# SyncE's part of the experts' loop of an AdaLN block with attention and a top-4 mixture of experts, written as straight code

## The chip, the cores and the metric

The kernel runs on one core of one Trainium2 chip. The metric is the device time of a run in microseconds. The engines are TensorE (PE in the profile, its weight loads PEld), VectorE (DVE), ScalarE (ACT), GpSimd (POOL) and SyncE (SP). SyncE computes nothing here: it waits, works out addresses in its registers and issues DMAs. The profile leaves its register, branch, wait and issue instructions out of busy time, but lists them as SPq.

## What is computed

x is [4, 1024, 256] in float32. A modulation of six rows per batch is made from c and wmod. Attention with 16 heads and 4 key and value heads follows, then the part that matters here:

```python
h = _layernorm(x, axis=-1) * (1 + cb) + sb
x = x + gb * _L0_ffn_ref(h, router_w, gate_w, up_w, down_w)
# in _L0_ffn_ref: 32 experts, width 96, four per token
probs = jax.nn.softmax((x @ router_w.T).astype(jnp.float32), axis=-1)
rw, sel = jax.lax.top_k(probs, TOP_K)
rw = rw / jnp.sum(rw, axis=-1, keepdims=True)
# per expert e
w_tok = jnp.sum(jnp.where(sel == e, rw, 0.0), axis=-1)
h = jax.nn.silu(x @ gw.T) * (x @ uw.T)
acc = acc + w_tok[:, None] * (h @ dw.T)
```

## The kernel before

`attention` (lines 304 to 1127) does the norms, the attention, the router and the sorting of tokens by expert. GpSimd scatters every row of h four times into `h_slots` in DRAM, one region per expert (semaphores `sent`, four of them), and the place of its result into `idtab` (`scattered`). Two tables in SBUF come out of the sorting: `offtab`, the first slot of each of M = 160 tiles of 128 rows, and `etab`, the expert of each tile, four to a word.

`experts` (from line 1353) then works through the 160 tiles, and this is the stage that the change touches. It has one instruction stream per engine, bound by semaphores:

- SyncE, per tile m: load the tile's offset from `offtab` into a register (L1413); wait until TensorE has turned the tile eight before (x_turned, L1415), since there are FU = 8 buffers xg; gather the tile's 128 rows of h into xg (L1420); wait until the y of the tile 16 before has been scattered (y_sent, L1425), since there are LU = 16 buffers of ids; load the tile's 128 destinations into ids (L1426).
- TensorE, per step: two transposes of xg of tile m (L1477), gate and up products of tile m-1 (L1486), the transpose of the activated rows of tile m-2 (L1494), the down product of tile m-3 (L1501). For the expert's number it loads a word of `etab` now and then (`expert`, L1465 and around): three words for eight tiles.
- ScalarE copies xg's transpose (L1514), takes Silu (L1518), copies the second transpose (L1524). VectorE multiplies (L1551) and copies y into one of NH = 4 buffers `hrow` (L1557), once the scatter that last read it is done.
- GpSimd scatters y to `ydram` at the places in ids (L1444).

All five streams are written by `stepped` (L1395 to 1406): tiles 0 to 15 as straight code with Python integers, tiles 16 to 159 as a hardware loop over g, whose body is 16 tiles long, with indices and wait values computed in registers from g, and then the lag steps of the engines that have them. The loop is at L1403. In SyncE's step the calls of `sp.sem_inc(sp_go, 1)` stand behind each wait on a computed value; nothing waits for `sp_go`.

Behind its last tile SyncE loads gb and x_all (four loads of 1 MB, L1428 and L1430), waits for all y_sent (L1432), and loads 32 pieces yg of `ydram` (L1436). ScalarE, VectorE (L1565) and GpSimd weigh, sum and add them to x_all, and ScalarE stores the output.

Of the kernel before, what the change touches and what calls it, by code (L numbers as in the profile page):

```python
# [13 lines left out]
P = 128  # L14
B, N, D = 4, 1024, 256
H, KV, DH = 16, 4, 128
G = H // KV
T = N // P
# [12 lines left out]
E, TOPK, FI = 32, 4, 96  # L31
# [4 lines left out]
SLOTS = E * REGION + E * P  # L36
NH = 4
# [3 lines left out]
FU = 8  # L41
LU = 2 * FU
# [1296 lines left out]
def moe(nc, x1, rows_dram, idtab, h_slots, ydram, out, w4_all, etab, offtab, room_split, room_plain, room_probs, ident_sb, hrow, sent, scattered):  # L1339

    with ExitStack() as ctx:
        def sb(name, shape, dt=F32):
            return ctx.enter_context(nc.sbuf_tensor(name, shape, dt))

        banks = [ctx.enter_context(nc.psum_tensor(f"bank{i}", [P, 512], F32)) for i in range(8)]
        wgu = [room.rearrange("p (e c) -> p e c", e=E) for room in (room_split[:, 0:GU].bitcast(F32), room_plain[:])]
        wd = room_probs[:].rearrange("p (e d) -> p e d", e=E)
        experts(nc, banks, idtab, h_slots, ydram, wgu, wd, etab, offtab, ident_sb, x1, rows_dram, out, w4_all, hrow, sent, scattered)


def experts(nc, banks, idtab, h_slots, ydram, wgu, wd, etab, offtab, ident_sb, x1, rows_dram, out, w4_all, hrow, sent, scattered):

    with ExitStack() as ctx:
        sb = lambda name, shape, dt=F32: ctx.enter_context(nc.sbuf_tensor(name, shape, dt))
        sem = lambda name: ctx.enter_context(nc.semaphore(name))
# [9 lines left out]
        y_sent = [sem(f"y_sent{u}") for u in range(NH)]  # L1365
# [11 lines left out]
        stored = sem("out_stored")  # L1377
        send_go = sem("send_go")
        gated = sem("out_gated")
        sp_go = sem("sp_go")  # L1380
        x_turned = sem("x_turned")
        x_copied = sem("x_copied")
        gu_done = sem("gu_done")
# [6 lines left out]
        M = NSLOT_TILES  # L1390
# [7 lines left out]
        def stepped(eng, step, lag=0):  # L1398


            for m in range(LU):
                step(m, m % LU, True)
            with eng.Fori(1, M // LU) as g:  # L1403
                for k in range(LU):
                    step(g * LU + k, k, False)
            for m in range(M, M + lag):
                step(m, m % LU, True)

        @block.sync
        def _(sp):  # L1410
            def step(m, r, edge):
                u = r % FU
                off = sp.value_load(offtab[0:1, bass.ds(m, 1)], min_val=0, max_val=SLOTS - P)  # L1413
                if not edge or m >= FU:
                    sp.wait_ge(x_turned, m - FU + 1)  # L1415
                    sp.sem_inc(sp_go, 1)  # L1416
                if edge and m == 0:
                    for n in range(NH):
                        sp.wait_ge(sent[n], 16 * TOPK * B * T // NH)
                sp.dma_start(xg[u][:], h_slots[bass.ds(off, P), :]).then_inc(gathered[u], 16)  # L1420
                if edge and m == 0:
                    sp.wait_ge(scattered, 16 * B * T * TOPK)
                if not edge:
                    sp.wait_ge(y_sent[r % NH], (m - r) * (16 // NH) - 16 * (LU // NH - 1 - r // NH))
                    sp.sem_inc(sp_go, 1)  # L1425
                sp.dma_start(ids[r][:], idtab[bass.ds(off, P), :]).then_inc(id_loaded[r], 16)  # L1426
            stepped(sp, step)
            sp.dma_start(gb[:].rearrange("p b d -> p (b d)"), rows_dram[0:1].rearrange("a b d -> a (b d)").broadcast_to([P, B * D])).then_inc(gb_loaded, 16)  # L1428
            for b in range(B):
                sp.dma_start(x_all[:, b * T:(b + 1) * T], x1[b:b + 1].rearrange("o (t p) d -> p (o t) d", p=P)).then_inc(x1_loaded[b], 16)  # L1430
            for n in range(NH):
                sp.wait_ge(y_sent[n], 16 * (M // NH))  # L1432
            for t in range(B * T):
                if t >= CU:
                    sp.wait_ge(summed, (t - CU + 1) * (TOPK - 1))
                sp.dma_start(yg[:, t % CU], y_rows[t]).then_inc(y_loaded[t % CU], 16)  # L1436
# [221 lines left out]
```

## Time and profile before

| | us |
|---|---|
| median of 3 runs | 2285.68 (2284.91 to 2287.98) |
| the profiled execution | 2284.62 |
| its span | 2282.8 |
| its mean granted clock of TensorE | 0.949 |
| busy in the span: PE, PEld | 1984.7, 1660.8 |
| busy in the span: DVE, ACT, POOL | 1487.0, 1230.2, 1256.8 |

The first 1877 us are preparation, attention and sorting. SyncE's first gather of the experts is issued at 1878.37, the last at 2187.31, and the weighted sum runs from about 2205 to the end. All times of the trace are microseconds from the span's start. A wait is put down to what ended it. Gathers and transposes are numbered by tile here by counting them from the first: there is one gather and one pair of transposes per tile.

### The profile page before, as it was taken

The page shows a single profiled execution, that of the slowest core. Times are in us where ns is not written, and L with a number is a line of the kernel's source. Part 1 is how long each engine was busy: PE and PEld are TensorE (multiplying, and loading weights), DVE is VectorE, ACT ScalarE, POOL GpSimd, SP SyncE. Part 2 cuts the span into 40 slices and gives each one's busy share as a digit, 9 for nine tenths or more (in the row PEclk, how much of TensorE's full clock was granted, in tenths as well). Part 3 has the DMA queues.
Part 4 walks back from the last instruction along what each step waited for, and adds up shares of the span by engine and source line. Part 5 has one row for each costly group of instructions (what it writes and reads, how often), then busy time and mean ns, then how long its engine had stood idle before and what let it go on. Part 6 is the DMA issues. An engine that isn't in the chain of part 4 may idle for free. (4 is left out here: it accounts for less than half of the span.)

```text
span 2282.8 us, 41320 instructions
## 1 busy us (share of the span) xinstructions
PE 1984.7 (87%) x12005; PEld 1660.8 (73%) x12006; DVE 1487.0 (65%) x2952; ACT 1230.2 (54%) x2923; POOL 1256.8 (55%) x1416
## 2 busy tenths in 40 slices
PE   4289999999999999999999999999999818888830
PEld 3178888888888888888888888888888607666620
DVE  4157767688777777886777688777777723333348
ACT  1255665676565657665555676565656504434321
POOL 0262433388863426888433488853436754544547
PEclk8579999999999999999999999999999959999975
DMA  8821212142312213331212132312213324444487
GB/s 302 291 80 31 72 29 70 33 123 70 102 31 68 68 31 91 93 116 34 70 24 74 30 118 70 93 29 65 79 24 116 118 69 129 136 136 131 135 282 234
DMA packets 141814, 222.48 MB, mean 97 GB/s; under 512 B 44548, under 2 KB 99844, under 8 KB 136328
## 3 DMA queue, kind: packets, MB, share of 16 engines
q1 hardware_dynamic: 111208, 166.74, 25.0%
q0 software_dynamic: 17920, 37.84, 4.7%
q10 hardware_dynamic: 12512, 15.73, 2.0%
q8 instruction: 91, 1.49, 0.3%
q14 instruction: 83, 0.68, 0.1%
HBM read 113.19 MB, written 68.80 MB: 80 GB/s over the span
## 5 line engine op out<-in xcount | busy, mean ns | idle before, releaser
L749 ACT ACTIVATE room_probs<-banks,negmax 128x896 f32<-128x896 f32 (+7 forms) x512 | 380.4, 745 | 204.3 <-DVE negmax L864 202.6
L1018 POOL TENSOR_TENSOR room_plain<-room_plain 128x512 f32<-128x512 f32 x160 | 206.5, 1290 | 501.5 <-DMA room_plain<-room_plain 501.2
L870 DVE TENSOR_TENSOR pt<-banks,pt 128x512 fp32r<-128x512 f32 x576 | 388.2, 685 | 137.9 <-ACT pt L757 134.6
L757 ACT CAST pt<-banks 128x512 fp32r<-128x512 f32 x576 | 331.7, 589 | 193.9 <-PE o_ps L568 111.2
L864 DVE TENSOR_REDUCE negmax<-banks 128x1 f32<-128x896 f32 (+7 forms) x512 | 379.2, 752 | 83.0 <-PE banks L623 78.0
L632 PE MATMUL banks<-ident_sb,room_probs 128*128 128x128 f32 x2304 | 310.7, 273 | 3.8 <-DVE ysum L898 3.3
L566 PE MATMUL banks<-kbuf,qbuf 128*128 128x512 f32 (+3 forms) x768 | 281.6, 367 | 15.1 <-POOL qbuf L1031 11.2
L632 PEld LDWEIGHTS banks<-ident_sb,room_probs 128*128 128x128 f32 x2304 | 264.4, 141 | 31.1 <-DVE ysum L898 4.2
L566 PE MATMUL o_ps<-pt,vbuf 128*128 128x512 f32 x576 | 255.9, 444 | 15.9 <-DVE pt L870 14.4
L568 PE MATMUL banks<-kbuf,qbuf 128*128 128x512 f32 (+3 forms) x768 | 265.6, 346 | 0.0
L567 PE MATMUL banks<-kbuf,qbuf 128*128 128x512 f32 (+3 forms) x768 | 265.3, 345 | 0.0
L1444 POOL DMA_INDIRECT ydram<-hrow,ids x160 | 153.4, 959 | 177.9 <-DVE hrow L1557 144.5
L898 DVE SCALAR_TENSOR_TENSOR ysum<-banks,rrow,ysum 128x256 f32<-128x256 f32 x480 | 231.1, 481 | 25.6 <-PE banks L568 4.3
L568 PE MATMUL o_ps<-pt,vbuf 128*128 128x512 f32 x576 | 226.4, 393 | 0.0
L567 PE MATMUL o_ps<-pt,vbuf 128*128 128x512 f32 x576 | 226.1, 393 | 0.0
L566 PE MATMUL banks<-room_split 128*128 128x512 f32 (+1 forms) x576 | 209.9, 364 | 4.9 <-POOL room_split L1065 4.9
L1025 POOL TENSOR_TENSOR rot<-rot,room_plain 128x512 f32<-128x512 f32 x160 | 206.2, 1289 | 14.0 <-issue 0.6
L568 PE MATMUL banks<-room_split 128*128 128x512 f32 (+1 forms) x576 | 199.4, 346 | 0.0
L567 PE MATMUL banks<-room_split 128*128 128x512 f32 (+1 forms) x576 | 198.9, 345 | 0.0
L1031 POOL TENSOR_TENSOR qbuf<-rot,qbuf 128x512 fp32r<-128x512 f32 x128 | 165.2, 1291 | 57.2 <-ACT qbuf L740 56.8
L1551 DVE TENSOR_TENSOR act_out<-bank,sig 128x96 f32<-128x96 f32 x160 | 41.2, 258 | 230.8 <-ACT sig L1518 216.4
L566 PEld LDWEIGHTS banks<-kbuf,qbuf 128*128 128x128 f32 x768 | 146.7, 191 | 41.2 <-POOL qbuf L1031 14.3
(176 smaller groups left out, 4369.3 us busy)
## 6 DMA issues: line engine op xcount, KB each, us to landing
room_plain<-room_plain SPq DMA_DIRECT2D x320, 128.0 KB
room_split<-wsplit SPq DMA_DIRECT2D x15, 1536.0 KB, 6.6
xg<-h_slots SPq DMA_DIRECT2D x160, 128.0 KB, 2.1
yg<-ydram SPq DMA_DIRECT2D x32, 512.0 KB, 5.5
wobuf<-wosplit SPq DMA_DIRECT2D x15, 1024.0 KB, 8.8
h_slots<-hrow ACTq DMA_DIRECT2D x2, 4096.0 KB, 24.0
room_plain<-in_L_attn_x_dram SPq DMA_DIRECT2D x8, 512.0 KB, 4.6
xagain<-in_L_attn_x_dram SPq DMA_DIRECT2D x32, 128.0 KB, 2.1
```

The source lines that it names most:

```text
L566: pe.matmul(out, a(0), w(0), start=start, stop=False)
L567: pe.matmul(out, a(0), w(1), start=False, stop=False)
L568: return pe.matmul(out, a(1), w(0), start=False, stop=stop)
L632: last = pe.transpose(into[:, h * P:(h + 1) * P], turned_from(n, h, j * P, (j + 1) * P), ident_sb[:])
L749: act.activation(turned_from(n, h, 0, w), scored(s, 0, w), ACT.Exp, bias=negmax[:, s % 8:s % 8 + 1], scale=1.0, accum_out=lsum[:, n % 4, h ...
L757: act.copy(pt[:, a % 2, 0, :], bank("turn", n, j)).then_inc(pthi_done, 1)
L864: dve.tensor_reduce(negmax[:, s % 8:s % 8 + 1], scored(s, 0, w), AX_X, ALU.max, negate=True).then_inc(max_done, 1)
L870: dve.tensor_tensor(pt[:, a % 2, 1, :], bank("turn", n, j), f32(pt[:, a % 2, 0, :]), ALU.subtract).then_inc(pt_emptied, 1)
L898: dve.scalar_tensor_tensor(out=t, in0=y, scalar=r, in1=t, op0=ALU.mult, op1=ALU.add).then_inc(sum_done, 1)
L1018: pool.tensor_tensor(swapped[:, r % 2, :], swapped[:, r % 2, :], sin_sb[:, c * CW:(c + 1) * CW], ALU.mult).then_inc(sin_done, 1)
L1025: pool.tensor_tensor(rot[:, r % 2, :], rot[:, r % 2, :], swapped[:, r % 2, :], ALU.add).then_inc(rot_done, 1)
L1031: pool.tensor_tensor(rot_dest(p, unit, 1), rot[:, r % 2, :], f32(rot_dest(p, unit, 0)), ALU.subtract).then_inc(rotlo_done, 1)
```

## The change

SyncE's stream no longer uses `stepped`. It is a Python loop over all 160 tiles, so straight code: the index of the offset's load is a constant, and so are the values that the two waits compare with. `sp_go` and its increments are gone. The waits for `sent` and `scattered`, which stood ahead of the first gather and ahead of the first ids load, now both stand ahead of tile 0, and ahead of its offset's load. The order of the DMAs, their sizes, the buffers and what is waited for are otherwise as before; the other four engines keep `stepped` and their loops.

```diff
-        sp_go = sem("sp_go")
...
         @block.sync
         def _(sp):
-            def step(m, r, edge):
-                u = r % FU
-                off = sp.value_load(offtab[0:1, bass.ds(m, 1)], min_val=0, max_val=SLOTS - P)
-                if not edge or m >= FU:
+            for n in range(NH):
+                sp.wait_ge(sent[n], 16 * TOPK * B * T // NH)
+            sp.wait_ge(scattered, 16 * B * T * TOPK)
+            for m in range(M):
+                u, r = m % FU, m % LU
+                off = sp.value_load(offtab[0:1, m:m + 1], min_val=0, max_val=SLOTS - P)
+                if m >= FU:
                     sp.wait_ge(x_turned, m - FU + 1)
-                    sp.sem_inc(sp_go, 1)
-                if edge and m == 0:
-                    for n in range(NH):
-                        sp.wait_ge(sent[n], 16 * TOPK * B * T // NH)
                 sp.dma_start(xg[u][:], h_slots[bass.ds(off, P), :]).then_inc(gathered[u], 16)
-                if edge and m == 0:
-                    sp.wait_ge(scattered, 16 * B * T * TOPK)
-                if not edge:
-                    sp.wait_ge(y_sent[r % NH], (m - r) * (16 // NH) - 16 * (LU // NH - 1 - r // NH))
-                    sp.sem_inc(sp_go, 1)
+                if m >= LU:
+                    sp.wait_ge(y_sent[r % NH], 16 * ((m - LU) // NH + 1))
                 sp.dma_start(ids[r][:], idtab[bass.ds(off, P), :]).then_inc(id_loaded[r], 16)
-            stepped(sp, step)
```

## Rows read from the trace of the kernel before

**Rows 1.** Busy time by stretch; columns: us, PE, PEld, DVE, ACT, POOL, clock, DMA.

```profile
2032.00:2063.00 31.00, 26.17 (x144) 19.94 (x144) 10.25 (x33) 12.31 (x48) 15.34 (x16) 1.00 0.45 134
...
2205.00:2283.00 78.00, 0.00 (x0) 0.00 (x0) 65.08 (x96) 15.17 (x32) 53.31 (x64) 0.50 0.78 273
```

**Rows 2.** Chain of work that ended last, 1929.5 to 2190, shares of it by line.

```profile
by line: issue 26.7%; SPq L1413 23.7%; SPq L1420 18.2%; SPq L1426 18.1%; DMA ydram<-hrow,ids 4.0%; PE bank L1486 3.3%; DMA xg<-h_slots 1.7%; PE bank L1501 1.7%; PE bank L1477 1.1%; SPq L1425 0.8%; SPq L1416 0.8%; SPq L1415 0.8%; SPq L1403 0
```

**Rows 3.** Waits from 1960 to 2180: who for what, total us, times, longest.

```profile
PEld bank L1486 <- issue: 46.2, 81, 1.1
...
PEld bank L1477 <- DMA xg<-h_slots: 16.0, 45, 0.7
```

**Rows 4.** SyncE's DMA issues in order of time; columns: start, length, what.

```profile
1878.37 0.38 SPq L1420 DMA_DIRECT2D xg<-h_slots  x1
...
1883.81 1.49 SPq L1426 DMA_DIRECT2D ids<-idtab  x1
...
1887.65 0.34 SPq L1420 DMA_DIRECT2D xg<-h_slots  x1
...
1889.25 0.34 SPq L1420 DMA_DIRECT2D xg<-h_slots  x1
...
1905.26 0.33 SPq L1420 DMA_DIRECT2D xg<-h_slots  x1
...
1939.67 0.34 SPq L1420 DMA_DIRECT2D xg<-h_slots  x1
...
2117.09 0.33 SPq L1420 DMA_DIRECT2D xg<-h_slots  x1
...
2118.91 0.33 SPq L1420 DMA_DIRECT2D xg<-h_slots  x1
...
2187.31 0.34 SPq L1420 DMA_DIRECT2D xg<-h_slots  x1
```

**Rows 5.** SyncE's register and branch instructions, 1878 to 2190 (shortest/median/longest ns), and one load.

```profile
L1413 SPq FUSED_REGOPS  x294: 51/152/161, 1879.7 to 2186.8; - x147
...
L1413 SPq TENSOR_LOAD <-offtab x159: 262/270/660, 1879.3 to 2186.5; - x159
...
L1403 SPq COMPARE_BRANCH  x9: 40/45/58, 1938.3 to 2188.3; - x9
...
2098.35 0.54 SPq L1413
```

**Rows 6.** DMA queues, 1878 to 1907: the packets of queue 14.

```profile
q14 instruction: 1, 0.01, 0.1%
```

**Rows 7.** TensorE's transposes of xg in order of time: tiles 24, 25, 31 to 33, 159.

```profile
1928.57 0.38 PE L1477 MATMUL bank<-ident_sb,xg 128*128 128x128 f32 x2
1930.68 0.38 PE L1477 MATMUL bank<-ident_sb,xg 128*128 128x128 f32 x2
...
1940.58 0.38 PE L1477 MATMUL bank<-ident_sb,xg 128*128 128x128 f32 x2
1942.00 0.38 PE L1477 MATMUL bank<-ident_sb,xg 128*128 128x128 f32 x2
1944.39 0.39 PE L1477 MATMUL bank<-ident_sb,xg 128*128 128x128 f32 x2
...
2189.54 0.38 PE L1477 MATMUL bank<-ident_sb,xg 128*128 128x128 f32 x2
```

**Rows 8.** The end of the experts, from timeline and chain, and one scatter in the loop.

```profile
2112.67 2.97 DMA ydram<-hrow,ids
...
2188.82 8.07 SPq L1430 DMA_DIRECT2D x_all<-x  x4
...
2189.54 7.34 DMA ydram<-hrow,ids
...
2193.62 1.13 PE L1501 MATMUL bank<-room_probs,at 96*128 x4
...
2205.26 3.61 DMA yg<-ydram
```

## The prediction

> **What bounds the kernel now.** I read the stages first: one window of the experts' loop beside the one behind it [rows 1]. From 2032 to 2063 us TensorE is busy 26.17 of 31 us, at the full clock, and GpSimd 15.34, so no engine is full. From 2205 us on TensorE does nothing and VectorE works 65 of 78 us: that last stage is out of the change's reach. Then the chain of work over the loop [rows 2]: its largest named parts are three lines of SyncE, the offset's load (L1413) and the two DMA issues (L1420, L1426); the 26.7% called issue is the small register steps between them. Then who waits for whom [rows 3]: TensorE's weight loads stand 16.0 us, 45 times, before the transposes for the landing of xg, though eight buffers of xg exist. So the gathers are not far ahead, they arrive just in time, and SyncE paces the experts. Last, SyncE's own issues in order of time [rows 4]. Tile 32 is gathered at 1939.67, tile 159 at 2187.31: 247.64 us for 127 tiles, 1.950 each. The waits cost SyncE next to nothing there: neighbouring tiles at 2117.09 and 2118.91 lie 1.82 apart, and that is two DMA issues of 0.33, the load's 0.27 [rows 5] and register work.
>
> **The change, part by part.** *The tile's steps on SyncE.* The first 16 tiles are straight code with constant indices already, so the trace has the new form. 1887.65 to 1889.25 is 1.60 us a tile, against 1.82 for the quickest in the loop [rows 4]; the 0.22 are the computed index of the load and the computed values of the two waits, which show as extra register instructions (L1413 has 294 of them for 147 loads, two each, of 51 to 161 ns) [rows 5]. The new tile has two waits where that one had none. A wait that is already met must fold into a neighbour or stand for itself at under 0.05; I add 0.02 for both, bounds 0 and 0.10. Base: 1.62.
>
> *Loads that take longer.* The median load is 0.27, the longest 0.66 [rows 5]. Some in each round of 16 take about 0.53 instead, as the one of 0.54 at 2098.35 [rows 5]; counted at three or four, that is 0.06 a tile. Nothing in the change removes them. That makes 1.68.
>
> *The branch.* One compare-and-branch of 0.04 with its register steps goes per 16 tiles [rows 5], so some hundredths a tile; they are within the 1.950 already.
>
> *Code.* 144 more tiles of instructions must be brought in. Over the first 16 tiles, in which SyncE is in straight code, one packet of queue 14 carries instructions, of 0.01 MB [rows 6]. The stretch has stalls that the 1.60 leaves out: an ids issue of 1.49 us at 1883.81 instead of 0.33, and others. With all of them, 1878.37 to 1905.26 is 26.89 us for 15 tiles, 1.793 each [rows 4]. Part of that comes from other engines, which bring in their own code in the same stretch and not later. So code costs between 0 and 0.19 a tile; I take 0.05. SyncE alone then needs 1.73 a tile, bounds 1.62 and 1.85.
>
> The Trainium skill (Runtime: NRT & Kernel Launch, Instruction fetch mechanics) says that a sequencer streams its code in blocks through a DMA queue of its own while it executes, so that crossing a block is mostly hidden, and that a taken branch out of the blocks held forces a fetch. By its first half code would cost nothing and SyncE would need 1.68, by which the forecast stays as it is, since TensorE is then the bound all the more. Its second half would make the loop itself dear; the branch at the back edge takes 0.058 us at the most [rows 5], so that is not seen here.
>
> *What is late next: TensorE.* Its loop is not changed. When data is there a tile takes 1.42 us (1940.58 to 1942.00), but a tile in which it loads a word of expert numbers takes more (1942.00 to 1944.39 is 2.39) [rows 7]. Three words are loaded for every eight tiles; these are the gaps before L1486 that the waits call issue, 46.2 us over 220 [rows 3]. An average comes from the one stretch in which TensorE had fallen behind and never waited for data: from 1928.57 (tile 24) to 1942.00 (tile 32) [rows 7], 13.43 us for eight tiles, 1.68. The back edge of its loop, every 16 tiles, adds about 0.25 (2.39 for tile 32 against 2.11 for the like tile 24), so 1.70. The same tiles by their medians in the steady loop, with 1.42 for those that now wait, sum to 27.9 for 16, 1.75. I take 1.72. SyncE may run eight tiles ahead, so single stalls of it are hidden, and only an average over TensorE's would show.
>
> *Sum.* First transposes of tile 32 at 1942.00, of tile 159 at 2189.54 [rows 7], so 247.5 us for 127 tiles. At 1.72 it is 218.4: 29.1 us less. Before tile 32 TensorE is mostly its own bound, as the stretch just read shows, so I let only 1 us go there.
>
> *The end of the experts.* Behind the last tile SyncE issues gb and four loads of x_all, 8.07 us of issuing from 2188.82 [rows 8]. They collide with the last scatters of y, one of which takes 7.34 us, where 2.97 is seen in the loop [rows 8]. From the last transposes (2189.54) to the first yg load (2205.26) it is 15.7 us. The last products end at 2194.75; a copy, a scatter's issue and 2.97 of landing would end at about 2199.5. With SyncE eight tiles ahead x_all is loaded beside the last tiles of TensorE, and 5.7 are to be had at the end. The scatters beside it are slower then: each y buffer is used every fourth tile, and 7.34 with some 1.8 us around it (a copy, the issue of 0.96, which is 15.34 / 16 of [rows 1], and two hops; an estimate) for four tiles is 2.3 a tile for five or six tiles, some 3 us back. Net 3 less, bounds 6 less and 1 more.
>
> *The waits moved.* The waits for `sent` and `scattered` now stand ahead of the first load, and the gather of tile 0 is queued behind `scattered` too, and with it TensorE. SyncE comes to them at 1877, and the first gather leaves at 1878.37 with no standing wait: nothing, within 0.2. The y_sent wait of a tile holds its ids load and the next gather behind it. It asks for a scatter 16 tiles back, whose product TensorE makes 13 back, so it has some two tiles' room even with SyncE eight ahead: nothing as long as a scatter lands in about 3 us.
>
> 2284.6 (the profiled execution: span 2282.8 and 1.8 around it) - 29.1 - 1 - 3 = 2251.5. The median of the runs shown is 1.1 above that execution; I say 2252.
>
> **The rivals.** *SyncE stays the bound.* For it: its 1.73 and TensorE's 1.72 are a tie within their bounds, and the only straight stretch measured ran at 1.79. At 1.793 the last gather leaves at 1878.4 + 159 x 1.793 = 2163.5, 23.8 earlier than now; the end keeps its collision, since SyncE is not ahead: 2261. At 1.85 it leaves at 2172.5: 2270. Against it: much of that stretch's loss falls together with other engines' start. *Code loading makes it slower.* Place: every block of SyncE's straight code. Price: SyncE must average over 1.98 to lose more than 0.2% (159 x 0.03 is 4.8 us); that is a stall of 1.2 us, as at 1883.81, in every fourth tile on top of 1.68. At a stall of 1.5 in every fourth it is 2.05: 159 x (2.05 - 1.94) = 17 us, 2302. Against it: three stalls in 16 tiles, of which one was that long. *The scatters take over.* At 1.72 a tile the DMA engines are busier by an eighth; once a scatter lands later than 4 x 1.72 - 1.8 = 5.1 us, the four y buffers pace VectorE and so TensorE. At 5.9 it is 1.92 a tile, 2280, no change. Against it: 2.97 in the loop [rows 8], with the DMA engines under half busy. *It does nothing*, because the computed values were not what SyncE spent its time on: the 0.22 measured between the two forms speaks against it; about 2283.
>
> **How the numbers follow.** TensorE's pace or a near tie 0.58 (2243 to 2258: 1.70 to 1.75 a tile, the end 6 to 0 less); SyncE still the bound 0.30 (2256 to 2270); the scatters or no effect 0.06 (2275 to 2288); slower by code 0.05, and 0.01 for lesser gains between. The range 2244 to 2269 leaves out the last cases and thin ends of the first two. Within 0.2%, 4.6 us, is about what a measurement of this kernel can tell from no change. Faster by more than that 0.90, same 0.05, slower 0.05.
>
> **What would show it.** In the profile after: SyncE's gathers 1.6 to 1.75 apart where it doesn't wait, and x_turned waits that stand, since TensorE is the bound; the idle time of TensorE's weight loads on xg near 0; transposes 1.70 to 1.75 apart on average over tiles 32 to 159; instruction packets of queue 14 all through the experts, with SyncE's stalls beside them; x_all issued before TensorE's last tiles, and the last scatter nearer 3 us. Gathers at 1.8 with TensorE still waiting for xg would be the first rival; gathers about 2 us apart with long issues the second; VectorE waiting for y_sent the third.

## The result, and the profile after

The kernel after takes 2250.56 us in the median of 4 runs (2248.46 to 2255.59), the kernel before 2286.83 beside it. The ratio is 0.984, with a 95% interval from 0.982 to 0.986: 1.6% faster, 36 us, where 2252 was forecast from 2285.7. The profiled execution took 2248.46, its span is 2246.6.

SyncE's gathers in order of time, after (start, length, what): tile 32, four neighbours, and tile 159; they answer to [rows 4].

```profile
1933.62 0.34 SPq L1418 DMA_DIRECT2D xg<-h_slots  x1
...
2099.19 0.33 SPq L1418 DMA_DIRECT2D xg<-h_slots  x1
2100.83 0.33 SPq L1418 DMA_DIRECT2D xg<-h_slots  x1
2102.43 0.33 SPq L1418 DMA_DIRECT2D xg<-h_slots  x1
2104.03 0.33 SPq L1418 DMA_DIRECT2D xg<-h_slots  x1
...
2149.59 0.33 SPq L1418 DMA_DIRECT2D xg<-h_slots  x1
```

127 tiles now take 215.97 us, 1.701 each instead of 1.950. A tile without a stall takes 1.60 (2100.83 to 2102.43), with both waits in it.

TensorE's transposes of tiles 32 and 159, after, for [rows 7], and SyncE's issues at the end, for [rows 8]:

```profile
1936.58 0.38 PE L1471 MATMUL bank<-ident_sb,xg 128*128 128x128 f32 x2
...
2152.33 0.38 PE L1471 MATMUL bank<-ident_sb,xg 128*128 128x128 f32 x2
```

```profile
2150.96 10.48 SPq L1424 DMA_DIRECT2D x_all<-x  x4
2168.84 1.28 SPq L1430 DMA_DIRECT2D yg<-ydram  x3
```

The 36.2 us between the spans are these. Tile 32 is turned at 1936.58 instead of 1942.00: 5.4. Tiles 32 to 159 take 215.75 instead of 247.54: 31.8. From the last transposes to the first yg load it is 16.5 instead of 15.7: 0.8 back. From there to the end it is 77.8 instead of 77.5.

SyncE's own instructions in the experts, after, by line (ns, shortest/median/longest), for [rows 5], then the packets of queue 14 from 1960 to 2120:

```profile
L1415 SPq TENSOR_LOAD <-offtab x160: 263/272/716, 1877.9 to 2148.9; - x160
L1415 SPq FUSED_REGOPS  x160: 152/152/186, 1878.4 to 2149.2; - x160
L1415 SPq SEQ_ASSERT  x160: 18/18/37, 1878.6 to 2149.4; - x160
```

```profile
q14 instruction: 7, 0.06, 0.1%
```

There is one group of register steps per load now, not two. The lines of the two waits (L1417, L1420) have no instruction of their own at all, so a wait for a constant must be carried by another instruction. Code arrives all through the stage, some 8 KB every 24 us.

Who waited for whom from 1960 to 2140, after, for [rows 3] (total us, times, longest):

```profile
PEld bank L1480 <- issue: 26.6, 40, 1.2
...
PEld bank L1471 <- DMA xg<-h_slots: 2.2, 5, 0.6
```

```profile
by line: PE bank L1480 34.8%; PE bank L1495 19.7%; issue 10.6%; PE bank L1471 10.6%; PE bank L1488 5.0%; DMA xg<-h_slots 3.4%; ACT xt L1508 3.1%; SPq L1415 2.8%; DMA ydram<-hrow,ids 2.7%; POOL ydram L1438 2.6%; SPq L1421 2.1%; SPq L1418 1.9
```

The second fence is the chain from 1929.5 to 2150, for [rows 2]. Both views read as if TensorE were the bound now: it hardly waits for xg, and the chain runs through its lines. Yet SyncE's pace (1.701) and TensorE's (1.699) are the same, and SyncE never gets more than about two tiles ahead, so its wait for x_turned never stands. This trace can't say who leads. The first experiment does.

### The profile page after: what moved, and what is told of

Same layout as the page of the kernel before. It is cut to its first block and busy times, and to the rows that moved or that the text cites. A ratio compares the mean times of both kernels' runs of the same rounds, so it can differ in the third digit from the quotient of the medians.

```text
span 2246.6 us, 40770 instructions
## 1 busy us (share of the span) xinstructions
PE 1964.1 (87%) x12005; PEld 1661.2 (74%) x12006; DVE 1486.3 (66%) x2952; ACT 1230.2 (55%) x2923; POOL 1256.7 (56%) x1416
## 3 DMA queue, kind: packets, MB, share of 16 engines
q8 instruction: 91, 1.49, 0.3%
## 5 line engine op out<-in xcount | busy, mean ns | idle before, releaser
L858 DVE TENSOR_TENSOR rot<-banks,room_plain 128x512 f32<-128x512 f32 x160 | 110.2, 689 | 103.5 <-ACT room_plain L732 95.5
```

## The experiments

Times are medians of 4 runs of each kernel, ratios are to the kernel before on the same chip with 95% intervals. Pace is the mean distance of the transposes of tiles 32 to 159; the end is from the last transposes to the first yg load. The kernel before took 2282.5 to 2284.8 us beside these runs and 2286.8 beside the kernel after, so a distance to the kernel after is given as two numbers where it matters: between the medians, and between the gains over each one's own kernel before.

### Less work on SyncE alone

```diff
-                off = sp.value_load(offtab[0:1, m:m + 1], min_val=0, max_val=SLOTS - P)
+                off = sp.value_load(offtab[0:1, m:m + 1])
```

> The kernel after, with SyncE's offset load without its bounds (no assert and less register work behind it), so that SyncE needs less for a tile and nothing else changes. In the trace of after SyncE's gathers are 1.70 us apart over tiles 32 to 159, and TensorE's transposes too, so the two can't be told apart there. Theory (TensorE is the bound at 1.70, SyncE equal to it by chance): SyncE runs ahead until it waits for x_turned, TensorE stays at 1.66 to 1.70 a tile, the time within 5 us of after (2246 to 2251). Rival (SyncE still paces): SyncE's tile falls by about 0.2 us and TensorE follows to whatever is its own pace; if that is 1.6 or less, 14 us or more are gained (2236 or less).

Measured: 2227.26 us, 0.976 (0.974 to 0.977), another 19 to 23 us below the kernel after. The assert and the 152 ns of register steps behind each load are gone. SyncE's gathers and TensorE's transposes of this run:

```profile
1902.93 0.33 SPq L1418 DMA_DIRECT2D xg<-h_slots  x1
1904.25 0.35 SPq L1418 DMA_DIRECT2D xg<-h_slots  x1
...
2124.13 0.33 SPq L1418 DMA_DIRECT2D xg<-h_slots  x1
```

```profile
1930.58 0.38 PE L1471 MATMUL bank<-ident_sb,xg 128*128 128x128 f32 x2
...
2136.40 0.38 PE L1471 MATMUL bank<-ident_sb,xg 128*128 128x128 f32 x2
```

SyncE's own waits from 1960 to 2120 (total us, times, longest):

```profile
SPq L1418 <- PE bank L1471: 13.9, 23, 0.9
```

A tile costs SyncE 1.32 without a stall, and it now runs eight tiles ahead: the last gather leaves at 2124.13, 12.3 us before its transposes, and its wait for x_turned, which never stood in the kernel after, stands 23 times. TensorE's pace is 205.82 / 127 = 1.621, and it waits for xg no more. TensorE's instructions are those of the kernel after, so 1.62 is its own pace, below the 1.70 that it ran at there. So in the kernel after SyncE still led. What TensorE lost there doesn't show as waits for xg: from tile 32 to 159 its idle time before L1480, put down to the copy of xt and to issue, is 20.3 us in the kernel after and 12.7 here. That is most of the 9.9 us between the two; why the view puts it there is not shown. The theory on record, TensorE as the bound at 1.70, falls; the rival holds (2236 or less was its figure).

The end falls from 16.5 to 12.6, since x_all is loaded beside the last tiles:

```profile
2126.83 7.27 SPq L1424 DMA_DIRECT2D x_all<-x  x2
...
2149.01 1.28 SPq L1430 DMA_DIRECT2D yg<-ydram  x3
```

### The loop kept, the same edit

```diff
-                off = sp.value_load(offtab[0:1, bass.ds(m, 1)], min_val=0, max_val=SLOTS - P)
+                off = sp.value_load(offtab[0:1, bass.ds(m, 1)])
```

> The kernel before, its loop on SyncE kept, with the bounds of the offset's load left out and nothing else: index, wait values and increments are as before. If SyncE's own time for a tile is all that matters, the edit takes the same 0.2 to 0.28 us from a tile as it does in straight code, so 1.95 falls to 1.67 to 1.75 and the time to 2245 to 2258, as much as the whole change brought. If the loop has a cost of its own that only straight code takes away, less: 2265 or more.

Measured: 2244.73 us, 0.982 (0.981 to 0.984). From the kernel before, one edit in the loop brings 40 us, as much as the whole change or a little more. The two gathers are neighbours in the loop, 1.57 apart; over tiles 32 to 159 (1935.12 to 2151.77) it is 1.706. The trace is of an execution of 2250.18 us, some 5 above the median.

```profile
2109.07 0.33 SPq L1420 DMA_DIRECT2D xg<-h_slots  x1
2110.64 0.33 SPq L1420 DMA_DIRECT2D xg<-h_slots  x1
...
2151.77 0.33 SPq L1420 DMA_DIRECT2D xg<-h_slots  x1
```

What counts is SyncE's time per tile, by whatever step it is cut; being straight code is one way.

### One pass of the loop

```diff
-            stepped(sp, step)
+            for m in range(LU):
+                step(m, m, True)
+            with sp.Fori(0, 1) as g:
+                for k in range(M - LU):
+                    step(g * M + (LU + k), k % LU, False)
```

> The kernel before, with SyncE's loop turned into a loop of one pass whose body holds the 144 tiles 16 to 159: indices and wait values are still computed in registers and the increments of sp_go stay, but there is no back edge any more, and the code is as long as in after or longer. Theory (the computed indices and values are what SyncE spent its time on): gathers still 1.85 to 1.95 apart, 2276 to 2284. Rival (the loop itself, its branch and what is fetched behind it, was the cost): gathers at 1.70, about 2251. Rival (long code stalls SyncE): gathers over 2.0, 2290 or more.

Measured: 2261.00 us, 0.991 (0.989 to 0.993): none of the three. The run doesn't test what it was meant to. SyncE's lines show why:

```profile
L1413 SPq TENSOR_LOAD <-offtab x159: 262/272/655, 1879.3 to 2161.4; - x159
L1413 SPq FUSED_REGOPS  x159: 152/152/159, 1879.6 to 2161.7; - x159
```

```profile
L1416 SPq EVENT_SEMAPHORE  x152: 17/17/17, 1891.1 to 2161.9; - x152
```

One group of register steps per load, as in straight code: with a single pass the index and the wait values had been turned into constants. What is left of the old form is the increments of `sp_go`, each an instruction of its own (L1416 and its like behind the second wait). So the run measures the increments:

```profile
2066.12 0.34 SPq L1420 DMA_DIRECT2D xg<-h_slots  x1
2067.84 0.34 SPq L1420 DMA_DIRECT2D xg<-h_slots  x1
```

1.72 for a tile without a stall against 1.60 after, 0.06 for each of the two. On average it is (2162.14 - 1935.39) / 127 = 1.785 against 1.701, and 10 to 15 us in the time. The rest, 1.950 to 1.785, is what the hardware loop adds: the computed index, the computed wait values and the back edge. Of the change's 36 us 10 to 15 are the increments and 21 to 26 are that. The loop of nine passes without its increments wasn't tried, so their share inside it is inferred from this run.

### TensorE's stream straight too

```diff
-            stepped(pe, step, 3)
+            for m in range(M + 3):
+                step(m, m % LU, True)
```

> The kernel after, with TensorE's stream written straight as well: one word of expert numbers is loaded for every four tiles (40 loads in place of 59) and there is no back edge. SyncE is as in after. Theory (TensorE is the bound): some 0.1 us a tile less on TensorE, partly taken since SyncE needs 1.70 with its stalls; at most 3 us gained, and TensorE's loads wait for xg again. Rival (SyncE paces): no change at all, TensorE waits for xg about as much longer as it got quicker. Second rival: straight code on TensorE brings stalls of its own, since its instructions for a tile are many, and it gets slower, 2255 or more.

Measured: 2254.63 us, 0.987 (0.986 to 0.989), 4 to 8 us above the kernel after, with ratios whose intervals just meet. Neither the gain of the theory nor "no change at all" is what the trace shows. The trace is of an execution of 2260.74 us, 6 above the median, so it shows the harm larger than it is in the median. The pace is 1.768, worse, and TensorE waits for xg again, 14.9 us in 160. SyncE had become slower, though its stream is untouched. Its issues of ids, their lengths by line from 1960 to 2120 (ns), and two of them:

```profile
L1421 SPq DMA_DIRECT2D ids<-idtab x90: 332/333/2064, 1960.8 to 2119.1; - x90
```

```profile
2035.35 2.06 SPq L1421 DMA_DIRECT2D ids<-idtab  x1
...
2054.16 0.84 SPq L1421 DMA_DIRECT2D ids<-idtab  x1
```

Queue 8 has an instruction packet in the window from 2035 to 2038 (0.02 MB), and 10 of them from 1960 to 2120, where the kernel after has none:

```profile
q8 instruction: 1, 0.02, 3.5%
```

In the kernel after, the longest ids issue of those 160 us is 0.35. Each of the 10 packets overlaps an issue of SyncE that takes 0.47 to 2.06, and from tile 32 to 159 the ids issues add up to 51.9 us instead of 42.3, which is all of the 8.5 us that SyncE's gathers take longer. So while TensorE's code is fetched, a DMA issue of SyncE can stand for up to 2 us, and this SyncE had no time to spare; that the fetch holds it is read from the times, which no edit tested alone. The second rival's figure, 2255, is nearly met, but the stalls are SyncE's and not TensorE's.

### Both

```diff
-                off = sp.value_load(offtab[0:1, m:m + 1], min_val=0, max_val=SLOTS - P)
+                off = sp.value_load(offtab[0:1, m:m + 1])
...
-            stepped(pe, step, 3)
+            for m in range(M + 3):
+                step(m, m % LU, True)
```

> The kernel after with SyncE's load without bounds and TensorE's stream straight too. With the bounds kept, straight code on TensorE made it slower: SyncE's ids issues beside a 16 KB packet of queue 8 (TensorE's code) took 0.8 to 2.1 us instead of 0.33, once in about 16 us, and TensorE waited for xg again. Theory (that was the harm, and SyncE had no time to spare for it): here SyncE runs up to eight tiles ahead and swallows the stalls, so TensorE's pace is its own straight pace, 1.61 or a little less with a third fewer word loads; 2220 to 2228. Rival (straight code stalls TensorE itself): TensorE's transposes over 1.65 apart although xg has landed long before, 2232 or more.

Measured: 2206.61 us, 0.966 (0.964 to 0.969), below the expected 2220 to 2228. The stalls are absorbed, and TensorE's own straight pace was guessed too slow:

```profile
1925.76 0.38 PE L1471 MATMUL bank<-ident_sb,xg 128*128 128x128 f32 x2
1927.18 0.38 PE L1471 MATMUL bank<-ident_sb,xg 128*128 128x128 f32 x2
...
2110.65 0.38 PE L1471 MATMUL bank<-ident_sb,xg 128*128 128x128 f32 x2
```

1.456 on average, close to the 1.42 of a tile without any stop: straight code had taken nearly all that the word loads and the back edge cost TensorE, not only a third of the loads. The same edit costs 4 to 8 us where SyncE leads and brings 21 to 23 where SyncE has time.

### x_all earlier

```diff
+                if m % 4 == 0 and 32 <= m < 32 + 4 * B * T:
+                    t = (m - 32) // 4
+                    b = t // T
+                    sp.dma_start(x_all[:, t:t + 1], x1[b:b + 1, t % T * P:(t % T + 1) * P].rearrange("o (t p) d -> p (o t) d", p=P)).then_inc(x1_loaded[b], 16)
...
-            for b in range(B):
-                sp.dma_start(x_all[:, b * T:(b + 1) * T], x1[b:b + 1].rearrange("o (t p) d -> p (o t) d", p=P)).then_inc(x1_loaded[b], 16)
```

GpSimd's wait for each batch of x_all counts all its eight pieces accordingly, here and in the runs below.

> The kernel after, with the four loads of x_all behind the last tile split into 32 loads of one token tile each, one issued behind every fourth tile from tile 32 on. In after the end of the experts (last transposes to first yg load) is still 16.5 us, with a scatter of 8.6 us, and SyncE issues x_all for 10.5 us there. Theory (the collision with x_all costs about 6 us): the end shrinks to about 10 us; SyncE gains 32 issues of 0.33 to 0.4 us plus waits, 11 us over the stage if SyncE paces and 0 to 3 if TensorE does. So 2244 to 2247 by TensorE as the bound, 2250 to 2256 by SyncE as the bound. Rival (the long scatters at the end have another cause): the end stays at 15 us or more.

Measured: 2250.73 us, 0.986 (0.984 to 0.988), the same as the kernel after. The end is 9.5 us instead of 16.5 (2162.78 to the yg load), so the collision with x_all was the cause of its length. The pace rose from 1.699 to 1.769, 9 us over 127 tiles. The 32 issues take 14.0 us of SyncE, 0.44 each; its offset loads take 35.9 us in those tiles instead of 43.0, which gives part of it back, and why they are shorter is open. That the pace gave way at all is a second sign that SyncE led, since the next run has the same transfers beside its tiles and keeps its pace.

```profile
1938.06 0.38 PE L1473 MATMUL bank<-ident_sb,xg 128*128 128x128 f32 x2
...
2162.78 0.38 PE L1473 MATMUL bank<-ident_sb,xg 128*128 128x128 f32 x2
```

The same pieces where SyncE has time, with the load's bounds left out:

```diff
-                off = sp.value_load(offtab[0:1, m:m + 1], min_val=0, max_val=SLOTS - P)
+                off = sp.value_load(offtab[0:1, m:m + 1])
...
+                if m % 4 == 0 and 32 <= m < 32 + 4 * B * T:
...
-            for b in range(B):
```

> The kernel after with SyncE's load without bounds and x_all loaded in 32 pieces, one behind every fourth tile from 32 on. With either alone the end (last transposes to first yg load) went from 16.5 us to 12.6 and to about 9.5. Theory: SyncE has the time for the 32 issues now, TensorE keeps 1.61 a tile, and the end falls to about 9.5 to 10: 2227 less 3, 2222 to 2225. Rival (SyncE's 32 issues of 0.4 us count in full): 12 us back, 2236 or more.

Measured: 2225.36 us, 0.974 (0.972 to 0.975). TensorE keeps 1.618 and the end is 9.5: the issues are hidden, as the theory had it, and the transfers beside the tiles don't slow TensorE at this pace. The 2 us below the run without the pieces are within the intervals.

### All three, by either queue

The pieces on SyncE, from tile 16 on:

```diff
-                off = sp.value_load(offtab[0:1, m:m + 1], min_val=0, max_val=SLOTS - P)
+                off = sp.value_load(offtab[0:1, m:m + 1])
...
+                if m % 4 == 0 and 16 <= m < 16 + 4 * B * T:
...
-            stepped(pe, step, 3)
+            for m in range(M + 3):
+                step(m, m % LU, True)
```

> All of it: SyncE's load without bounds, TensorE's stream straight, x_all in 32 pieces, from tile 16 on. If the effects add up: the time of the run with no bounds and straight TensorE, less some 3 us for the end, about 2218 to 2224. If straight TensorE code is harmful in itself: above the run with no bounds and x_all early.

Measured: 2220.37 us, 0.973 (0.971 to 0.974): within the range given, which had been worked out from too slow a TensorE, and 14 us worse than without the pieces. The end is 9.2 instead of 17.1, but the pace is 1.576 instead of 1.456, 15 us. At 1.46 a tile SyncE has nothing to spare again: among these tiles 28 of the pieces are issued, in 14.4 us, and its gathers from tile 32 to 159 take 200.2 us instead of 185.7.

The pieces on ScalarE's queue, two in each of its 16 straight tiles, the other two edits as before:

```diff
...
+                if edge and m < LU:
+                    for t in range(2 * m, 2 * m + 2):
+                        b = t // T
+                        act.dma_start(x_all[:, t:t + 1], x1[b:b + 1, t % T * P:(t % T + 1) * P].rearrange("o (t p) d -> p (o t) d", p=P)).then_inc(x1_loaded[b], 16)
```

> SyncE's load without bounds and TensorE's stream straight, as in the run that gave 2206.6, and x_all loaded in 32 pieces by ScalarE's queue, two in each of the tiles 0 to 15, so that none of the issues is SyncE's. With all three edits and the pieces on SyncE it was 2220.4, though the end had shrunk from 17.1 to 9.2 us: SyncE's gathers went from 1.45 to 1.57 us a tile and TensorE's transposes from 1.46 to 1.58. Theory (the 32 issues counted in full since SyncE is the bound again at that pace): here transposes stay at 1.46, the end is some 9 to 10 us, and the time is 2197 to 2202, if the first 16 tiles lose no more than 2 us to the 4 MB. Rival (the load of x_all beside the tiles is what slows them, by whatever queue): the tiles 0 to 31 take several us more and the time is 2206 or more.

Measured: 2204.65 us, 0.964 (0.962 to 0.966), not told apart from 2206.61 by the intervals. Transposes of tiles 0, 16, 32 and 159 and the first yg load:

```profile
1883.11 0.69 PE L1469 MATMUL bank<-ident_sb,xg 128*128 128x128 f32 x2 [27.89 <-DMA xg<-h_slots]
...
1912.37 0.38 PE L1469 MATMUL bank<-ident_sb,xg 128*128 128x128 f32 x2
...
1935.54 0.38 PE L1469 MATMUL bank<-ident_sb,xg 128*128 128x128 f32 x2
...
2118.82 0.38 PE L1469 MATMUL bank<-ident_sb,xg 128*128 128x128 f32 x2
```

```profile
2128.00 1.27 SPq L1428 DMA_DIRECT2D yg<-ydram  x3
```

The pace is 1.443 and the end 9.2. This run alone can't tell issues from transfers, since its pieces are loaded before tile 16 is done and not beside tiles 32 to 159; that the issues were what hurt in the run before is read from their 14.4 us there. But tiles 0 to 16 took 29.3 us against 24.8 without the pieces (1878.09 to 1902.90): beside a 4 MB load they lose 4.5 of the 8 us that the end gains. Both theories of the expectation have a part. The best kernels of the study are this one and the one before the pieces, 3.5% below the kernel before.

## Why the prediction came out as it did

- *What bounds the kernel now* was right: SyncE, by its own steps per tile. The edit of the load in the unchanged loop shows it (40 us).
- *The tile's steps.* 1.60 for the new form held to the hundredth. The 0.02 for the two waits was not needed: they fold into their neighbours, which was one of the two ways named. That the 0.22 were "the computed index of the load and the computed values of the two waits" was incomplete: 0.12 of it are the two increments of `sp_go`, which the step didn't price, though the straight tiles from 8 on had one each, and take 1.65 in the trace before.
- *Loads that take longer, and code.* 0.06 and 0.05 were put on the quickest tile, and the trace shows 1.701 - 1.60 = 0.10 for both together. The 0.06 counted three or four slow loads in 16 tiles where the trace before has 18 over 0.45 us in 127, some 0.04 a tile; after, the loads' mean is 0.338 against a median of 0.272, so 0.07 of the 0.10 are loads. SyncE's 1.73 was 0.03 too much, all in all.
- *What is late next: TensorE* is the step that failed. 1.72 was forecast as its own pace, bounds 1.70 to 1.75, and it is 1.62. The stretch of eight tiles it was read from [rows 7], 13.43 us, seemed a stretch of TensorE alone, since data was waiting. The same tiles, 24 to 32, take 12.74 in the run without bounds, and so do later ones in the same place of the loop (72 to 80). The stretch did hold one wait for xg, 0.3 us before the transposes at 1938.80; what the other 0.4 were is open. The upper bound, the medians of the steady loop, held starvation in them. The 0.25 for the back edge, read from one tile, was about right: eight tiles with it take some 0.3 more (13.02 against 12.74).
- So of the two cases the rival *SyncE stays the bound* (0.30) came true, and not the forecast's case (0.58): the paces are no near tie but 0.08 apart, 10 us over the tiles. The time lies below the rival's own range (2256 to 2270). Its price of 2261 was made with SyncE at 1.793, the average of the straight stretch with every stall in it. At the 1.73 of the prediction's own sum it would have been 2251. The forecast was hit because two paces that lay 0.01 apart in it give nearly the same time, and not because its mechanism was right. Its terms missed both ways too: the tiles gave 31.8 for 29.1 and the start 5.4 for 1, while the end took 0.8 where it was to give 3. That this sums to 36 against 33 is luck.
- *Before tile 32* 1 us was allowed and 5.4 came. The prediction took TensorE for its own bound there, but 5.1 of the 5.4 lie between tiles 16 and 24, where TensorE waits in the kernel before. The gather of tile 21, issued at 1917.78, lets it stand for 1.76 us, and behind that the granted clock falls. The transposes of tile 21, then the window behind them with its clock of 0.54 (nearly all at the lower level, 1.2 GHz):

```profile
1921.54 0.44 PE L1477 MATMUL bank<-ident_sb,xg 128*128 128x128 f32 x2 [1.76 <-DMA xg<-h_slots]
```

```profile
1922.70:1925.90 3.20, 3.13 (x11) 2.73 (x11) 0.68 (x2) 0.55 (x3) 0.00 (x0) 0.54 0.39 110
```

  Tiles 21 to 23 took 9.5 us by that. In the kernel after the clock is 1.00 in the same window and they take 5.3. The prediction's rows begin at tile 24, behind this. Only one execution of each kernel has a trace, so how often it happens is not shown.
- *The end*: 3 less was forecast, with SyncE eight tiles ahead. It was not ahead, and the end got 0.8 longer. Where it is ahead, in the run without bounds, the end is 12.6 against 15.7: the size, 3, was right under its condition. That a collision with x_all makes it long is shown by the runs with early pieces (9.5).
- *The waits moved* cost nothing to speak of: the first gather left at 1878.89 instead of 1878.37, 0.5 later where 0.2 was allowed, but in the other runs it leaves anywhere from 1875.67 to 1881.11.
- *Slower by code, the scatters, no effect* did not come. The stall of 1.49 us at 1883.81, from which the code rival took its price, stands beside a 16 KB packet of queue 8 that starts at 1883.90: TensorE's code and not SyncE's.

The Trainium skill (Runtime: NRT & Kernel Launch, Instruction fetch mechanics) calls the crossing of a code block mostly hidden. For SyncE's own code the trace agrees: seven packets in 160 us, and 0.10 us a tile for all stalls together. For another engine's it does not, as the ids issues of up to 2.06 us beside TensorE's code show. The blocks of queue 14 here are 0.06 MB / 7, some 8 KB.

## What to carry to other kernels

An engine that only issues DMAs can be the bound while every busy share is low. Take the distance between its issues without a stall, and cut whatever is in it: here the bounds of a load, increments and computed values counted alike, and straight code was only one way to be rid of them. When two engines run at the same pace, neither the waits nor the chain tell who leads; make one of them quicker by itself. And an edit's worth depends on who leads: straight code on TensorE cost 4 to 8 us in one kernel and brought 21 to 23 in the next.

## What the hardware showed that I had not expected

- A DMA issue of SyncE took up to 2.06 us instead of 0.33 beside a 16 KB instruction packet of TensorE's queue; the packets and the long issues come together about every 17 us in the run with straight TensorE code.
- A wait for a constant takes no instruction of its own in straight code and no time if it is met (1.60 a tile with two waits as without); with an increment behind it, it costs 0.06.
- Leaving out the bounds of a register load saves 0.28 us of SyncE per load in straight code (1.60 to 1.32), as much as the load's own 0.27.
